# Negated row maxima carried as three bf16 parts through the transpose and the selector products

### Which function is being tuned?

```python
# first attention: 16 heads of 8, keys and values from the context
attn = jnp.einsum('bqhd,bkhd->bhqk', Q, K) * SCALE
attn = jax.nn.softmax(attn, axis=-1)
O = jnp.einsum('bhqk,bkhd->bqhd', attn, V).reshape(B, xN, DIM)
...
# second attention, twice: 16 heads of 32, on the tokens themselves (the mask
# is applied after the softmax), then on the context
a = jax.nn.softmax(jnp.einsum('bhsd,bhtd->bhst', q, k) * D ** (-0.5), axis=-1)
if causal:
    a = a * mask
o = jnp.einsum('bhst,bhtd->bhsd', a, v)
...
x = x + _L0_xattn_ref(...); x = x + _L0_ffn_ref(...)
x = x + _L1_xattn_ref(...); x = x + _L1_ffn_ref(...)
```

### Which lines change?

After the maxima of a unit, DVE splits `nm` into three bf16 parts: the rounded value, the rounded remainder, and what is left. The three parts stand beside each other in a bf16 tile `nm3` (12 of every 32 columns). PE transposes that tile with a bf16 identity as the moving operand of a matmul, ACT copies it to a bf16 `nmT`, and the selector products run in bf16, with a selector that picks, and so adds, all three parts. Each step of the split stands behind a drain (`after()`).

```diff
-        rdx = sb("rdx", [P, 512])
+        rdx = sb("rdx", [P, 2 * HEADS])
...
-        nm = rdx[:, 0:P]
-        nmT = rdx[:, P:2 * P]
+        nm = rdx[:, 0:HEADS].rearrange("p (g k) -> p g k", g=NG)
+        nm_rest = rdx[:, HEADS:2 * HEADS].rearrange("p (g k) -> p g k", g=NG)
+        nm3 = sb("nm3", [P, P], BF16)
+        nm_part = [nm3[:, :].rearrange("p (g k) -> p g k", g=NG)[:, :, 4 * k:4 * k + 4] for k in range(3)]
+        nmT = sb("nmT", [P, P], BF16)
+        pickb = sb("pickb", [P, 4, P], BF16)
+        identb = sb("identb", [P, P], BF16)
...
-                        last = mm(core[0:CTX, g, j * P:(j + 1) * P], pick[r, j, 0:CTX], nmT[r, :],
+                        last = mm(core[0:CTX, g, j * P:(j + 1) * P], pickb[r, j, 0:CTX], nmT[r, :],
                                   start=False, stop=(j == 3), skip_group_check=True)
...
-                    tr(obank[:, 0:P], nm, ident).then_inc(s_anmt, 1)
+                    mm(obank[:, 0:P], nm3[:, :], identb[:, :], start=True, stop=True).then_inc(s_anmt, 1)
...
-                        last = mm(core[0:T, g, c * P:(c + 1) * P], pick[r, c, 0:T], nmT[r, :],
+                        last = mm(core[0:T, g, c * P:(c + 1) * P], pickb[r, c, 0:T], nmT[r, :],
                                   start=False, stop=(c == 3), skip_group_check=True)
...
-                    tr(m0[:, 0:P], nm[:, :], ident).then_inc(s_nmt, 1)
+                    mm(m0[:, 0:P], nm3[:, :], identb[:, :], start=True, stop=True).then_inc(s_nmt, 1)
...
+            def split_maxima():
+
+                after()
+                copy(nm_part[0], nm)
+                after()
+                v_.tensor_tensor(nm_rest, nm, nm_part[0], ALU.subtract)
+                after()
+                copy(nm_part[1], nm_rest)
+                after()
+                return v_.tensor_tensor(nm_part[2], nm_rest, nm_part[1], ALU.subtract)
+
...
-                last.then_inc(s_anm, 1)
+                split_maxima().then_inc(s_anm, 1)
...
-                v_.tensor_reduce(nm[:, :].rearrange("p (g k) -> p g k", g=NG)[:, :, 0:4],
-                                 core[:, :, 0:4 * T].rearrange("p g (c t) -> p g c t", c=4),
-                                 AX.X, ALU.max, negate=True).then_inc(s_nm, 1)
+                v_.tensor_reduce(nm, core[:, :, 0:4 * T].rearrange("p g (c t) -> p g c t", c=4),
+                                 AX.X, ALU.max, negate=True)
+                split_maxima().then_inc(s_nm, 1)
...
-        c[p % 32 == k, 318 + 128 * k:318 + 128 * k + 128] = 1.0
+        c[(p % 32 < 12) & (p % 4 == k), 318 + 128 * k:318 + 128 * k + 128] = 1.0
```

More of the change, by code:

```diff
@@ L975, in half_a @@
                     act.wait_ge(s_anmt, u.n(1, 1))
-                    af(nmT, obank[:, 0:P], ACT.Copy).then_inc(s_anmT, 1)
+                    af(nmT[:, :], obank[:, 0:P], ACT.Copy).then_inc(s_anmT, 1)
                 if h:
@@ L1334, in _ @@
             v_.memset(count1[:, :], 0.0)
-            v_.memset(nm, 0.0)
+            v_.memset(nm3[:, :], 0.0)
             v_.memset(v_all[:, :], 0.0).then_inc(s_made, 1)
             dve.wait_ge(s_const, 48)
+            copy(pickb[:, :, :], pick)
+            copy(identb[:, :], ident)
             copy(ltri[:, :], xx[:, :]).then_inc(s_made, 1)
@@ L1384, in maxima_a @@
                     dve.nop(nofuse=True)
[L1385 to L1388, removed]
-                last.then_inc(s_anm, 1)
+                    v_.tensor_reduce(nm[:, 2 * k:2 * k + 2, :],
+                                     core[:, 2 * k:2 * k + 2, 0:4 * CTX]
+                                     .rearrange("p g (j t) -> p g j t", j=4),
+                                     AX.X, ALU.max, negate=True)
+                split_maxima().then_inc(s_anm, 1)
             def reciprocals_a(t):
```

### What does the profiler show before the change?

The page is one execution under the profiler, slowest core; times in us unless marked ns, Lnnn a source line. Parts: engine busy times, 40 slices in busy tenths (PEclk is TensorE's granted clock), DMA queues, the critical chain, the costliest instruction groups (busy, mean ns, idle before and its releaser), DMA issues. The chain is left out here.

```text
span 2906.6 us, 95814 instructions
## 1 busy us (share of the span) xinstructions
PE 2525.1 (87%) x34936; PEld 1874.4 (64%) x34936; DVE 2035.2 (70%) x6395; ACT 1580.5 (54%) x3466; POOL 1578.8 (54%) x2644
## 2 busy tenths in 40 slices
PE   6999999967774899999999999999999999845567
PEld 4666666645553777777777777777777777633333
DVE  3667777753332588888888888888888888643345
ACT  3445555521111577777777777777777777621112
POOL 1222222226552456666666666666667666546654
PEclk9999999979997899999999999999999999865555
DMA  8211111101112000000000000000000000001137
GB/s 247 59 37 39 39 39 39 41 21 40 38 36 99 5 8 8 8 8 6 8 8 8 8 8 8 8 8 8 7 7 8 8 8 7 5 13 38 42 104 208
DMA packets 152817, 97.62 MB, mean 34 GB/s; under 512 B 42111, under 2 KB 144145, under 8 KB 151714
## 3 DMA queue, kind: packets, MB, share of 16 engines
q1 hardware_dynamic: 133410, 74.58, 8.9%
q0 software_dynamic: 18944, 16.91, 2.1%
HBM read 53.63 MB, written 39.03 MB: 32 GB/s over the span
## 5 line engine op out<-in xcount | busy, mean ns | idle before, releaser
L1124 POOL TENSOR_SCALAR st_h<-st_h 128x1 f32<-128x1 f32 x192 | 36.3, 189 | 566.0 <-DVE st_h L1325 554.0
L1624 DVE TENSOR_REDUCE rdx<-core 128x16 f32<-128x1920 f32 (+1 forms) x128 | 284.4, 2222 | 70.4 <-PE core L764 70.3
L1216 POOL DMA_INDIRECT list_d<-pay,dest x256 | 269.3, 1052 | 118.5 <-issue 104.4
L1051 ACT ACTIVATE kbd<-core 128x1024 f32<-128x1024 f32 (+1 forms) x256 | 246.9, 1016 | 33.5 <-PE core L802 28.8
L797 PE MATMUL core<-qT,pTm 32*128 32x128 f32 (+1 forms) x4096 | 238.7, 289 | 0.4 <-ACT rdx L1037 0.4
L802 PE MATMUL core<-rdx,cst 32*128 32x128 f32 (+1 forms) x4096 | 236.1, 277 | 1.0 <-issue 0.8
L802 PEld LDWEIGHTS core<-rdx,cst 32*128 32x128 f32 (+1 forms) x4096 | 190.8, 188 | 6.7 <-issue 2.5
L764 PEld LDWEIGHTS core<-pTm,qT 32*128 32x128 f32 x4096 | 125.8, 186 | 99.9 <-issue 94.4
L797 PEld LDWEIGHTS core<-qT,pTm 32*128 32x128 f32 (+1 forms) x4096 | 174.6, 187 | 19.3 <-issue 10.8
L1008 ACT ACTIVATE pT<-bank 128x512 f32<-128x512 f32 x72 | 43.0, 597 | 225.6 <-PE bank L705 153.4
L1068 ACT ACT_TABLE_LOAD x128 | 164.2, 1283 | 2.3
(11 more groups left out here) (240 smaller groups left out, 7472.0 us busy)
## 6 DMA issues: line engine op xcount, KB each, us to landing
c_d<-zeros SPq DMA_DIRECT2D x64, 256.0 KB
xn_d<-xnS SPq DMA_DIRECT2D x128, 64.0 KB
vS<-c_d SPq DMA_DIRECT2D x32, 256.0 KB, 3.4
oT<-c_d SPq DMA_DIRECT2D x32, 256.0 KB, 3.5
big<-in_w SPq DMA_DIRECT2D x1, 4096.0 KB, 12.2
yb<-y_d SPq DMA_DIRECT2D x64, 64.0 KB, 1.8
list_d<-pay,dest POOLq DMA_INDIRECT x256
out<-kT SPq DMA_DIRECT2D x64, 64.0 KB, 2.8
```

The lines of the kernel that those rows point to most:

```text
L1051: af(pTb[0:u.T, 2 * k:2 * k + 2, :], core[0:u.T, 2 * k:2 * k + 2, :], ACT.Exp, scale=SCALE).then_inc(s_pexp, 1)
L1216: g_.indirect_dma_start(out=list1_d, out_offset=bass.IndirectOffsetOnAxis(ap=dest[:, v.bs, k:k + 1], axis=0), in_=pay[:, v.bs, k, :], in_o ...
L1624: v_.tensor_reduce(nm[:, :].rearrange("p (g k) -> p g k", g=NG)[:, :, 0:4], core[:, :, 0:4 * T].rearrange("p g (c t) -> p g c t", c=4), AX ...
```

### What were the times without the change?

| | |
|---|---|
| median of 3 runs | 2899.24 us (2897.72 to 2901.14) |
| the profiled execution | 2908.37 us, span 2906.6 us |
| PE busy in the span | 2525.1 us (87%), 34,936 instructions |
| DVE busy | 2035.2 us (70%), 6,395 |
| ACT busy | 1580.5 us (54%), 3,466 |
| POOL busy | 1578.8 us (54%), 2,644 |
| PE and DVE busy, 180 to 500 us (first attention) | 306.97 and 234.84 of 320 us |
| PE and DVE busy, 1200 to 1800 us (second attention) | 581.20 and 516.96 of 600 us |
| granted PE clock in these two stretches | 1.00 |

### What happened to the run time?

Run time went up by 4.6%.

The changed kernel took 3034.56 us (median of 8 runs, 3026.07 to 3043.13) against 2899.92 us for the kernel before: ratio 1.046, 95% interval 1.0444 to 1.0477. It is slower by 134.6 us, about twice the forecast.

What follows compares the result with a forecast made beforehand. TensorE and VectorE were both taken as full in the second attention, VectorE then becoming the only limit: +77 us, taken as +65, and about nothing from the first attention, so 2899 + 65 = 2964 us, range 2925 to 2995.

Steps and rivals of the forecast that it cites:

- The main cause: Second attention: VectorE, as full as TensorE, becomes the only limit; +0.6 us per unit, times 128 = +77 us.
- TensorE's gain: Second attention: faster selector products and transpose save TensorE about 0.55 us per unit, which falls into its own waits.
- VectorE's added time: Between the maxima and their transpose: four small operations, each behind a drain, add about 1.0 us per unit.
- The credit for VectorE's wait: Second attention, before the row maxima: VectorE's wait of 0.38 us per unit leaves it 0.4 us to give.
- Stalls beside GpSimd: Second attention: some time may come back where VectorE stalls beside GpSimd, so +65 us was taken instead of +77.
- The first attention: 64 units: maxima 1 us later, against 0.44 us of slack and 0.55 us of TensorE time saved; about nothing per unit.
- The prediction's other outcome: Both attentions: VectorE's stalls shrink over 0.6 us per unit, gaining 0.3 us in each of 192; faster by over 0.2%: 0.10.
- the half that was estimated: Four selector products on TensorE fill a slot of about 0.22 us; single-pass bf16 was to remove half of it.

### Why the direction was right and the size too small

**The main cause, right.** The prediction said that VectorE is as full as TensorE in the second attention, so that four more operations per unit lengthen its period, while TensorE's gain falls into its own waits. The runs show it. The four split operations alone, in the kernel before, cost 150 us (3054.57 against 2904.61 us); placed where nothing waits for them, they cost 126 us (3030.24 us). The bf16 products without the split gain 61 us (2843.74 us). Where the operations stand is worth 24 us of this; that they are on VectorE is the cost. With the split in place the bf16 products gain nothing in the second attention: it took 1734.5 us with the split alone and 1745.2 us with both.

**The term that was mis-sized: VectorE's added time.** It was put at 1.0 us per unit, from a cast of 0.17 us with a gap of 0.08 us, and measured 1.31 us: 1.00 us of work and 0.31 us of gaps. The gaps came as forecast (four of 0.08 us). The shortest times agree too, 174 ns for each kind of split operation, but not the mean, 0.25 us. The operations in the changed kernel between 1200 and 2400 us (ns as min/median/max):

```profile
L1324 DVE CAST nm<-rdx x176: 174/176/474, 1205.8 to 2388.2; 128x16 bf16<-128x16 f32 x176
L1392 DVE TENSOR_TENSOR rdx<-rdx,nm x88: 174/277/472, 1206.3 to 2387.7; 128x16 f32<-128x16 f32 x88
L1396 DVE TENSOR_TENSOR nm<-rdx,nm x88: 174/274/351, 1207.0 to 2388.4; 128x16 bf16<-128x16 f32 x88
```

The long ones started while GpSimd was adding two 128x128 tensors in SBUF, and ended with that addition. Timelines of the changed kernel, VectorE and then GpSimd (start us, us, instruction):

```profile
1505.98 0.47 DVE L1324 CAST nm<-rdx 128x16 bf16<-128x16 f32 x1
1506.53 0.17 DVE L1392 TENSOR_TENSOR rdx<-rdx,nm 128x16 f32<-128x16 f32 x1
1506.78 0.34 DVE L1324 CAST nm<-rdx 128x16 bf16<-128x16 f32 x1
1507.18 0.17 DVE L1396 TENSOR_TENSOR nm<-rdx,nm 128x16 bf16<-128x16 f32 x1
```

```profile
1505.96 0.46 POOL L1231 TENSOR_TENSOR woT<-shared,xo 128x128 f32<-128x128 f32 x1
1506.63 0.45 POOL L1241 TENSOR_TENSOR ss<-woT,li3b 128x128 f32<-128x128 f32 x1 [0.20 <-POOL woT L1231]
```

Both long casts end within 0.05 us of the GpSimd addition beside them (1506.45 against 1506.42, 1507.12 against 1507.08); the two subtractions, which start outside the additions, take 0.17 us. Over the whole stage 210 of the 512 split operations start while such an addition is under way, and 206 of them end within 0.05 us of its end; of the other 302 only 7 take over 0.2 us. The excess is 1.00 - 4 x 0.174 = 0.30 us per unit, or 39 us over 128 units. No run took GpSimd's additions away, so this holds by the coincidence of the times. The Trainium skill (GPSIMD Engine Reference, Specifications) says that GpSimd shares its SBUF interfaces with VectorE and contends with VectorE instructions that have two SBUF inputs or run in a two-port mode. The trace agrees for the subtractions, which have two SBUF inputs and took 0.17 to 0.47 us. The casts, with one input, took 0.17 to 0.47 us as well; in which mode they ran no run shows.

**The credit for VectorE's wait, too large.** All of the 0.4 us that VectorE waited for the score rows was counted as spare. Between 1200 and 2400 us it fell only from 36.9 us over 96 units to 16.3 us over 89, from 0.38 to 0.18 us each. In one of two units TensorE waits for VectorE, in the unit shown 1.49 us and then 0.52 us for a GpSimd result that hangs on VectorE. Behind these waits its granted clock was 0.54 for some 3.7 us, in which eight products took 2.08 instead of 1.16 us, and it came late with the next scores. With ten idle products per two units added to TensorE, the clock was 0.99, the wait shrank to 2.4 us over 90 units and the kernel took 3010.91 us: 24 us less. The Trainium skill (TensorE: Matmul & The Clock Gate, What's actually happening) has the slow clock as the default, which activity lifts. The trace agrees, with 0.54 behind the idle stretch and 1.00 before and after it.

**Stalls beside GpSimd, a relief that did not come.** The prediction took 12 us off because VectorE's long operations beside GpSimd might shrink as the phases shift. Two of them grew and two shrank. Groups of VectorE, 1200 to 2400 us (busy us, mean ns | idle before, releaser), in the kernel before:

```profile
L1548 DVE SCALAR_TENSOR_TENSOR tmp<-xres,st_h,g_ln 128x128 f32<-128x128 f32 x48 | 53.1, 1107 | 1.2 <-POOL st_h L1127 1.0 <-issue 0.2
L1319 DVE CAST mask_b<-mask_f 128x64 bf16<-128x64 f32 x48 | 42.5, 886 | 3.5
L1553 DVE SCALAR_TENSOR_TENSOR xx<-tmp,st_h,b_ln 128x128 f32<-128x128 f32 x96 | 39.8, 415 | 7.3 <-issue 0.2
L1328 DVE TENSOR_SCALAR z<-xo,st 128x128 f32<-128x128 f32 x96 | 35.2, 366 | 0.8 <-POOL st L1127 0.8
```

In the changed kernel:

```profile
L1566 DVE SCALAR_TENSOR_TENSOR tmp<-xres,st_h,g_ln 128x128 f32<-128x128 f32 x44 | 51.3, 1165 | 0.1
L1324 DVE CAST mask_b<-mask_f 128x64 bf16<-128x64 f32 x44 | 44.1, 1003 | 3.2
...
L1571 DVE SCALAR_TENSOR_TENSOR xx<-tmp,st_h,b_ln 128x128 f32<-128x128 f32 x89 | 32.6, 367 | 7.0 <-issue 0.4
L1333 DVE TENSOR_SCALAR z<-xo,st 128x128 f32<-128x128 f32 x88 | 27.4, 311 | 0.0
```

`mask_b` and this `tmp` come once in two units, so they cost (117 + 58)/2 = 88 ns more per unit; `xx` and `z` come in every unit and gave back 48 + 55 = 103 ns. The balance is 0.015 us per unit, or 2 us.

The three terms are 39 + 0.18 x 128 + 10 = 72 us too little, on a forecast of +65 us that was 70 us short. Between the 15th and the 111th unit of the stage the account closes: a unit took 12.48 us before and 13.58 us after, 1.10 us more, which is the 1.31 us of the split less 0.20 us of wait. The stage as a whole grew by 125.5 us and not by 1.10 x 128 = 141 us, because its first and last units grew less; why they did is open.

**The first attention: an even result, for a reason that held in part.** It was to end even: the maxima come 1.0 us later, of which 0.44 us would fall into TensorE's slack and 0.55 us be paid by faster products. It went from 587.5 to 585.2 us. Each side came out smaller than its term: the split alone cost 25.7 us there (0.40 us per unit, where 1.0 - 0.44 = 0.56 us was counted), the products alone gained 28.2 us (0.44 us per unit). That the two errors are alike is luck. And the delay of the transpose is not the whole cost: with the split behind the release of the maxima, where no transpose waits for it, the first attention still took 16.2 us more.

**The way to a faster kernel, named but not taken.** The prediction's other outcome, about 2840 us, had VectorE's stalls shrink by more than 0.6 us per unit, so that TensorE's gain shows through in both attentions. The stalls stayed as they were. The gain did show through, at 2843.74 us, in the kernel without the split, where VectorE's order stayed as long as it was.

### What carries over to other kernels?

Before work moves from a 97% busy engine to one that is 86% busy, add the gaps behind dependent steps to the second one's busy time and look for its real waits: here they were 0.38 us per 12.5 us unit, and that was all it could take. A tiny operation here cost its shortest time of 0.17 us, a gap of 0.08 us, and up to 0.30 us more where another engine's operation was under way; take the mean of such operations in the stretch in question, not the shortest. TensorE, once it was the engine that waits, ran at a lower clock behind its waits, so its slack wasn't free time either. And ask first whether added precision is needed: in a softmax the shift cancels, and the kernel with one rounded part and no remainders took 61 us less than the kernel before.

### What was not expected of the hardware?

After two waits of 1.49 and 0.52 us, with a single transpose of 0.30 us between them, the granted clock of TensorE was 0.54 for the next 3.7 us. The four bf16 selector products, which run between f32 products of the same accumulation, took a slot of 0.06 us against 0.22 us in f32, less than the half that was estimated. But the f32 slots beside them grew. In units of 120 keys they went from 0.21 us (1510.91 to 1511.12) to 0.26 us (1524.93 to 1525.19), so that the columns of one unit took 1.45 us (1524.56 to 1526.01) where they had taken 1.95 us (1510.37 to 1512.32): 0.50 us saved.
